# Ten tables looked up by one-hot products, 16 gathered, grams by pairs of samples

### What does this kernel compute?

```python
e = jnp.stack([tbl_0[ids[:, 0]], ..., tbl_25[ids[:, 25]]], axis=1)      # 512 x 26 x 128, float32
combined = jnp.concatenate([dense_features[:, None, :], e], axis=1)     # 512 x 27 x 128
interactions = jnp.einsum('bfd,bgd->bfg', combined, combined)           # a 27 x 27 gram of each sample
z = jnp.concatenate([dense_features, interactions[:, _TRIU_I, _TRIU_J]], axis=1)   # 128 + 351
h = jnp.concatenate([z, dense_features], axis=1)                        # 607
h = jnp.maximum(h @ W_top1 + b_top1, 0.0)                               # 512
h = jnp.maximum(h @ W_top2 + b_top2, 0.0)                               # 256
y = h @ W_top3                                                          # 1
```

### What was edited?

Tables 6, 10 and 11 join the one-hot products for all samples; the part-time lookup is gone, and 16 tables are gathered. The ids lie as three rows of 171 (with a pad word behind each), so each one-hot block is written with 513 columns; the products still read 512. XT holds four samples' values of one feature side by side (RUN), so that copies into it write runs of four. A gram matmul takes two samples (64 weight columns, 56 moving columns) and writes one half of PSUM's partitions. The grams of a whole tile lie in PSUM's four banks; the copies to Z take a whole tile (half a tile in the last), 8 per engine. The order of steps is new: nine groups of gathered rows are turned among the one-hot products, and all grams come behind these.

```diff
-ONEHOT = [5, 9, 21, 22, 2, 3, 4]
-PARTLY, PARTLY_FROM = 6, 2
+ONEHOT = [5, 9, 21, 22, 2, 3, 4, 6, 10, 11]
...
+AHEAD = 9
...
+RUN = 4
+ODD = 171
+B_ODD = 3 * ODD
+FOURS = P // (4 * RUN)
...
-    return [(0, SIDE - QUADS), (SIDE - QUADS, SIDE)] if t == LAST else [(0, SIDE)]
+    return [(0, P // 2), (P // 2, P)] if t == LAST else [(0, P)]
...
+SCHEDULE = (
+    "gram0.0 weights1 weights2 weights3 rows2.1 pairs0.0 rows2.2 parts0.0 gram1.0 one0 relu0 "
+    "pairs1.0 hidden0 parts1.0 bias0 two0 rows2.3 gram2.0 one1 relu1 pairs2.0 hidden1 bias1 two1 "
+    "rows3.0 parts2.0 rows3.1 one2 relu2 hidden2 bias2 two2 rows3.2 rows3.3 "
+    "gram3.0 gram3.1 pairs3.0 parts3.0 pairs3.1 parts3.1 one3 relu3 one4 relu4 hidden3 bias3 hidden4 two3"
+)
...
-        if 1 <= i <= len(GROUPS):
-            steps += [("rows", 0, i - 1), ("out", "rows", 0, i - 1)]
...
+        if 1 <= i <= AHEAD:
+            at = divmod(i - 1, len(GROUPS))
+            steps += [("rows", *at), ("out", "rows", *at)]
...
-        onehot_ids = [sb(f"onehot_ids{i}", [P, B], i32) for i in range(3)]
+        onehot_ids = [sb(f"onehot_ids{i}", [P, 3, ODD + 1], i32) for i in range(3)]
...
-        XT = sb("XT", [P, TILES, P, SLOTS])
+        XT = sb("XT", [P, TILES, P // RUN, SLOTS, RUN])
...
+        grams = gram.rearrange("p b n -> p (b n)").rearrange("p (b n) -> p b n", b=FOURS)[:, :, 0:RUN * 2 * COLS]
+        grams = grams.rearrange("p b (r e c) -> p b r e c", r=RUN, e=2)
...
+        def pair_block(t, x, i, j):
+
+
+            p0, p1 = part_pieces(t)[x]
+            n, b0, b1 = rows_of(j), p0 // (4 * RUN), p1 // (4 * RUN)
+            src = grams[32 * i:32 * i + n, b0:b1, :, i % 2, :].rearrange("p b r (m x) -> p x m b r", x=4)
+            dst = Z[32 * j:32 * j + n, t % 2, :, p0:p1].rearrange("p m (b i r) -> p i m b r", i=4, r=RUN)
+            return dst[:, i, :, :, :], src[:, j, :, :, :]
...
-                        nc.vector.tensor_scalar(block(onehot_dve[n % RING], i), ids_of(i),
+                        nc.vector.tensor_scalar(onehot_dve[n % RING][0:PART, :], onehot_ids[i % 3][0:PART, :, 0:ODD],
                                                 row_id[0:PART, int(r == max_rows), c:c + 1], None,
                                                 ALU.is_equal).then_inc(onehot_ready, 1)
...
-                    for q in range(QUADS):
-                        quad = XT[:, t, s0 + 4 * q:s0 + 4 * q + 4, :]
-                        last = nc.tensor.matmul(psum[:, bank + q // 4, q % 4 * P:q % 4 * P + 4 * COLS],
-                                                quad, quad[:, :, 0:COLS], start=True, stop=True)
+                    if t >= 1:
+                        pe.wait_ge(pairs_act, pairs_done(t - 1, 0))
+                        pe.wait_ge(pairs_dve, pairs_done(t - 1, 0))
+                    for b in range(p0 // (4 * RUN), p1 // (4 * RUN)):
+                        for r in range(RUN):
+                            for i in (0, 2):
+                                two = XT[:, t, 4 * b + i:4 * b + i + 2, :, r]
+                                last = nc.tensor.matmul(grams[32 * i:32 * i + 64, b, r, :, :],
+                                                        two.rearrange("d e s -> d (e s)"), two[:, :, 0:COLS],
+                                                        start=True, stop=True)
```

More of the change, by code:

```diff
@@ L44 @@
 SPREAD = 112
-ONEHOT = [5, 9, 21, 22, 2, 3, 4]
-PARTLY, PARTLY_FROM = 6, 2
-GATHERED = [f for f in range(N_TABLES) if f not in ONEHOT + [PARTLY]] + [PARTLY]
+ONEHOT = [5, 9, 21, 22, 2, 3, 4, 6, 10, 11]
+GATHERED = [f for f in range(N_TABLES) if f not in ONEHOT]
 SLOT_DENSE = 26
-SLOTS_ONEHOT = [24, 25, 19, 20, 21, 22, 23]
+SLOTS_ONEHOT = [24, 25, 16, 17, 18, 19, 20, 21, 22, 23]
 SLOTS_GATHERED = [s for s in range(F) if s not in SLOTS_ONEHOT + [SLOT_DENSE]]
@@ L56 @@
 GROUP = 4
-GROUPS = [list(range(g, min(g + GROUP, len(GATHERED)))) for g in range(0, len(GATHERED), GROUP)]
-def group(t, g):
-    return [k for k in GROUPS[g] if t < PARTLY_FROM or GATHERED[k] != PARTLY]
+GROUPS = [list(range(g, g + GROUP)) for g in range(0, len(GATHERED), GROUP)]
+AHEAD = 9
 BIAS_ROW = P - 1
@@ L151, in order @@
         steps += [("out", "onehot", i)]
-        if 1 <= i <= len(GROUPS):
-            steps += [("rows", 0, i - 1), ("out", "rows", 0, i - 1)]
[L154 to L177, removed]
+        if 1 <= i <= AHEAD:
+            at = divmod(i - 1, len(GROUPS))
+            steps += [("rows", *at), ("out", "rows", *at)]
+    for word in SCHEDULE.split():
+        name = word.rstrip("0123456789.")
+        at = [int(x) for x in word[len(name):].split(".")]
+        steps += [(name, *at)]
+        if name in ("rows", "hidden"):
+            steps += [("out", name, *at)]
     return steps
@@ L185, in tower @@
     n_onehot = len(ONEHOT)
-    rows_per_part = [tables[f].shape[0] // PART for f in ONEHOT + [PARTLY]]
+    rows_per_part = [tables[f].shape[0] // PART for f in ONEHOT]
     max_rows = max(rows_per_part)
@@ L210, in tower @@
         table_lo = [sb(f"table_lo{i}", [P, max_rows, D], f32r) for i in range(2)]
-        onehot_dve = [sb(f"onehot_dve{i}", [P, B], f32r) for i in range(RING)]
-        onehot_act = [sb(f"onehot_act{i}", [P, B], f32r) for i in range(RING_ACT)]
-        distance = sb("distance", [P, B])
+        onehot_dve = [sb(f"onehot_dve{i}", [P, B_ODD], f32r) for i in range(RING)]
+        onehot_act = [sb(f"onehot_act{i}", [P, B_ODD], f32r) for i in range(RING_ACT)]
+        distance = sb("distance", [P, B_ODD])
         Z = sb("Z", [P, 2, SOURCES, P])
@@ L219, in tower @@
         Zp = [sb(f"Z_{x}", [P, 2, CHUNKS, P], f32r) for x in "hl"]
-        denseT = [sb(f"denseT_{x}", [P, TILES, 4, SIDE], f32r) for x in "hl"]
+        denseT = [sb(f"denseT_{x}", [P, TILES, P], f32r) for x in "hl"]
         w1p = [sb(f"w1p_{x}", [P, CHUNKS, H1], f32r) for x in "hl"]
@@ L234, in tower @@
         gram, featT = psum[:, 0:4, :], psum[:, 4:6, :]
+        grams = gram.rearrange("p b n -> p (b n)").rearrange("p (b n) -> p b n", b=FOURS)[:, :, 0:RUN * 2 * COLS]
+        grams = grams.rearrange("p b (r e c) -> p b r e c", r=RUN, e=2)
         ps1 = [psum[:, 6, :]] * LAST
-        ps1 += [gram[:, 2 + half, 0:H1 // 2] for half in range(2)]
+        ps1 += [psum[:, 6, 0:H1 // 2], gram[:, 0, 0:H1 // 2]]
         ps2 = psum[:, 7, 0:H2]
@@ L278, in tower @@
         stored = sem("stored")
-        banks = [("dense",)] + [s for s in order() if s[0] in ("rows", "hidden") or s == ("onehot", n_onehot)]
+        banks = [("dense",)] + [s for s in order() if s[0] in ("rows", "hidden")]
         copied = [s[1:] for s in order() if s[0] == "out"]
-        blocks = [(i, c) for i in range(n_onehot + 1) for c in range(rows_per_part[i])]
+        blocks = [(i, c) for i in range(n_onehot) for c in range(rows_per_part[i])]
         dve_blocks = [b for b in blocks if not by_act(rows_per_part[b[0]], b[1])]
         act_blocks = [b for b in blocks if by_act(rows_per_part[b[0]], b[1])]
[L291 to L298, removed]
         def written(bank):
-            if bank[0] == "onehot" and bank[1] < n_onehot:
+            if bank[0] == "onehot":
                 return onehot_used, sum(rows_per_part[:bank[1] + 1])
@@ L318, in bank_to_XT @@
             src = featT[:, banks.index(bank) % 2, :]
             if bank[0] == "dense":
-                return XT[:, :, :, SLOT_DENSE], src.rearrange("d (t p) -> d t p", t=TILES)
+                return XT[:, :, :, SLOT_DENSE, :], src.rearrange("d (t q r) -> d t q r", t=TILES, r=RUN)
             _, t, g = bank
-            k = len(group(t, g))
+            k = GROUP
             s = SLOTS_GATHERED[GROUPS[g][0]]
-            return (XT[:, t, :, s:s + k].rearrange("d p s -> d s p"),
-                    src[:, 0:k * P].rearrange("d (s p) -> d s p", s=k))
+            return XT[:, t, :, s:s + k, :], src[:, 0:k * P].rearrange("d (s q r) -> d q s r", s=k, r=RUN)
@@ L327, in repeats_of @@
         def repeats_of(bank):
             slot = SLOT_DENSE if bank[0] == "dense" else None
-            if bank[0] == "onehot" and bank[1] < n_onehot:
+            if bank[0] == "onehot":
                 slot = SLOTS_ONEHOT[bank[1]]
[L332 to L354, removed]
+            return [(XT[:, :, :, s, :], bank_to_XT(bank)[1]) for s in REPEATS.get(slot, [])]
+        def pairs_done(t, x):
+            return PAIR_COPIES * (PARTS_UP_TO[t] + x + 1)
+        def pair_block(t, x, i, j):
[4 more added lines that the diff above has]
+            return dst[:, i, :, :, :], src[:, j, :, :, :]
@@ L368, in load_ids @@
                     sp.wait_ge(onehot_ready_act, sum(b[0] <= i - 3 for b in act_blocks))
-                sp.dma_start(onehot_ids[i % 3][:, :],
-                             ids_by_table[i:i + 1, :].to_broadcast([P, B])).then_inc(ids_loaded[i % 3], 16)
+                sp.dma_start(onehot_ids[i % 3][:, :, 0:ODD],
+                             ids_by_table[i:i + 1, :, :].to_broadcast([P, 3, ODD])).then_inc(ids_loaded[i % 3], 16)
             def load_table(i):
```

(88 more changed lines are left out.)

11 lines of the change are left out of this document (3 added, 8 removed).

### What did one profiled run look like?

How to read it: one execution, slowest core, us unless ns; L and a number is a source line. 1 busy time by engine, 2 the same in 40 slices (tenths; PEclk the granted TensorE clock), 3 DMA queues, 4 the chain that set the end, 5 groups by cost and what they waited for, 6 DMA issues and landing times. The chain is left out here.

```text
span 129.9 us, 2056 instructions
## 1 busy us (share of the span) xinstructions
PE 105.5 (81%) x618; PEld 88.4 (68%) x618; DVE 78.9 (61%) x232; ACT 88.4 (68%) x210; POOL 78.5 (60%) x78
## 2 busy tenths in 40 slices
PE   6929983959989896877689999728999898896691
PEld 6917862738668576777577899515899668885670
DVE  5189529768969660757489995670047831878502
ACT  3057599999999973999989599553058944973130
POOL 1778877887878887877778878777778600000000
PEclk9996899999999999999999999997799999999999
DMA  1799999969899612211212112112212100000000
GB/s 52 228 254 311 268 357 259 262 172 228 247 268 334 150 39 49 61 49 52 58 43 66 40 40 59 42 43 64 52 51 62 42 20 0 0 5 0 0 0 1
DMA packets 6716, 14.06 MB, mean 108 GB/s; under 512 B 2217, under 2 KB 2986, under 8 KB 6706
## 3 DMA queue, kind: packets, MB, share of 16 engines
q1 hardware_dynamic: 4338, 9.08, 25.7%
q0 software_dynamic: 2368, 4.85, 13.9%
HBM read 13.93 MB, written 0.00 MB: 107 GB/s over the span
## 5 line engine op out<-in xcount | busy, mean ns | idle before, releaser
L418 POOL DMA_INDIRECT rows<-tbl,index x74 | 78.3, 1058 | 24.6 <-issue 21.9
L557 DVE COPY Z<-psum 32x56 f32<-32x56 f32 (+1 forms) x128 | 27.7, 216 | 21.9 <-PE psum L685 18.1
L426 ACT ACTIVATE XT<-psum 128x512 f32<-128x512 f32 (+2 forms) x34 | 32.6, 1060 | 4.6 <-PE psum L661 3.6
L685 PE MATMUL psum<-XT 128*128 128x112 f32 x256 | 31.2, 276 | 5.1 <-ACT XT L426 4.0
L426 ACT ACTIVATE Z<-psum 32x56 f32<-32x56 f32 (+1 forms) x128 | 26.4, 206 | 12.9 <-PE psum L685 10.1
L685 PEld LDWEIGHTS psum<-XT 128*128 128x128 f32 x256 | 29.7, 192 | 6.8 <-ACT XT L426 5.0
L527 DVE TENSOR_SCALAR onehot_dve<-onehot_ids,row_id 125x512 fp32r<-125x512 int32 (+1 forms) x60 | 23.7, 463 | 3.3 <-DMA onehot_ids<-ids_by_table 3.2
L643 PE MATMUL psum<-onehot_dve,table_hi 125*128 125x512 f32 (+1 forms) x60 | 19.3, 394 | 6.0 <-ACT table_hi L426 5.9
L643 PE MATMUL psum<-onehot_dve,table_lo 125*128 125x512 f32 (+1 forms) x60 | 20.0, 410 | 1.4 <-DVE table_lo L502 1.3
L643 PEld LDWEIGHTS psum<-onehot_dve,table_hi 125*128 125x128 f32 x60 | 10.7, 190 | 9.0 <-ACT table_hi L426 6.7
L661 PE MATMUL psum<-ident,rows 128*128 128x128 f32 x74 | 11.7, 276 | 5.8 <-DMA rows<-tbl,index 3.0
(11 more groups left out here) (43 smaller groups left out, 83.4 us busy)
## 6 DMA issues: line engine op xcount, KB each, us to landing
tables_raw<-tbl SPq DMA_DIRECT2D x4, 560.0 KB
onehot_ids<-ids_by_table SPq DMA_DIRECT2D x8, 256.0 KB, 6.7
tables_raw<-tbl SPq DMA_DIRECT2D x4, 448.0 KB
rows<-tbl,index POOLq DMA_INDIRECT x74, 2.6
w_raw<-w_pairs SPq DMA_DIRECT2D x1, 768.0 KB, 7.1
w1d<-w_dense SPq DMA_DIRECT2D x1, 512.0 KB, 6.1
w2s<-w SPq DMA_DIRECT2D x1, 512.0 KB
tables_raw<-tbl SPq DMA_DIRECT2D x4, 65.0 KB
```

The costliest lines, as they stand in the source:

```text
L418: pool.indirect_dma_start(rows[:, t % 2, k, :], None, tables[f], bass.IndirectOffsetOnAxis(ap=index[:, t, f:f + 1], axis=0),).then_inc(gat ...
L426: return nc.scalar.activation(dst, src, ACT.Copy)
L557: nc.vector.tensor_copy(*pair_block(batch, i, j)).then_inc(pairs_dve, 1)
L685: last = nc.tensor.matmul(psum[:, bank + q // 4, q % 4 * P:q % 4 * P + 4 * COLS], quad, quad[:, :, 0:COLS], start=True, stop=True)
```

### How long did it take before?

| What | Value |
|---|---|
| time, median of 3 (lowest to highest) | 131.39 us (131.12 to 132.52) |
| profiled execution: its own time, its span | 131.73 us, 129.9 us |
| busy: TensorE, ScalarE, VectorE, GpSimd | 105.5, 88.4, 78.9, 78.5 us |
| granted TensorE clock, mean | 0.974 of full speed |
| ScalarE busy from 15 to 45 us | 9.87, 9.88, 9.84 us of each 10 |
| last tile's second layer (8 instructions), its bias | 1.89 us, 0.69 us |
| four transposes on TensorE | 0.60 us |
| first layer: from one 512-column matmul to the next | 0.23 us |
| last gram matmuls: start, span of 32 instructions | 112.51 us, 3.80 us |
| output's store issued | 128.10 us |

### Did it help?

Slower: a run takes 21.8% more time than it did.

The changed kernel took 160.08 us (median of four, 159.59 to 163.46) against 131.25 us for the kernel before on the same chip: a ratio of 1.2185, 95% interval 1.2114 to 1.2257. It is slower by 28.8 us. Executions over 1.5% longer than the fastest of their kernel are left out of the ratios and, further on, of the medians; the profiled execution of the changed kernel was one of these (163.46 us, span 161.7 us).

What follows compares the result with a forecast made beforehand. The prediction took the one-hot stage, ending near 65 us, then TensorE's work of 54 us for four tiles, as the bounds; with 6 us of waits that made 125 us, range 115 to 137.

Steps and rivals of the forecast that it cites:

- 6 us of waits: Behind the one-hot stage: waits on copies, merging and the store take 6 us, shortened by the larger copies.
- The term for the one-hot stage: One-hot stage, grown by three tables: 6.2 us a table, the seventh beginning at 41.9, the stage ending near 65 us.
- The slow case: VectorE's one-hot blocks: at twice the cost per column, 0.67 us from start to start, a table about 6.9 us.
- its way to the other side: Slow blocks (0.67 us) in all ten tables and no overlap of gram halves: stage's end at 72, time 138 us.
- then TensorE sets the pace: After the one-hot stage: TensorE bounds the time, 13.5 us per tile, 54 for four.
- The grams: TensorE's grams per tile: about 7.6 us if pairs run singly, about half if column halves overlap; 6.5 taken.
- Gathers left the path: Gather queue: 64 gathers instead of 74 end near 90 us, before the last tile needs them.
- Copies into XT: ScalarE in the one-hot stage: two copies per table, 1.12 us each, fall to about 0.7 each in runs of four.

### Why was the prediction wrong?

The forecast was 125 us (115 to 137): the one-hot stage at 6.2 us a table to an end near 65 us, then 54 us of TensorE work and 6 us of waits. Measured: 160 us. Both terms were too small.

**The main cause: all grams now stand behind ten lookups instead of seven, and VectorE writes their blocks of ones and zeros at 6.64 us a table.** The first gram matmul starts at 73.0 us instead of 49.9, which is 23.1 of the 28.8 us lost. Two parts make it, and they overlap: with 512-column blocks put back alone the first gram came at 63.3 us and the ratio to the kernel before fell from 1.2185 to about 1.14; with the three added lookups left out it came at 56.5 us and the ratio was 1.080. From 40 to 70 us VectorE was busy all the time, ScalarE for 22.4 of the 30 us.

**The term for the one-hot stage was mis-sized.** The prediction took 6.2 us a table, between a table at ScalarE's pace and one at VectorE's slowest. The slow case held in full: 513-column blocks took 745 ns, eight of them 5.33 us, which is the 0.67 us from start to start that the prediction gave only to its way to the other side. The products ended at 72.4 us; that way had said 72. The rows of the kernel before showed what was at stake, though not that it would be lost: 480 ns for 512 columns and 350 ns for 256 is half a nanosecond a column, about twice as fast as the low parts, which took 1.50 us for 1280. The Trainium skill, "VectorE: DVE Perf Modes", section "What auto-detection actually checks", says that the two-port mode needs a single source and the destination in SBUF, with outermost counts both even or equal; three rows read and one run of 513 written are neither. The traces agree: 745 ns for that shape and 482 ns for two rows of 256 in an otherwise equal kernel.

**The step that failed most was "then TensorE sets the pace": 54 us of work and 6 of waits were 85.4.** TensorE was busy for 69.1 us of these and not for 54, and idle for 16 and not for 6. Four things make up some 24 of the 31 us beyond the 54, and the 6 us of waits would hardly have covered the rest.

- The grams were taken as 6.5 us a tile, between 7.6 without and half of that with an overlap of the two column halves. They took 7.92 us for 128 instructions, 62 ns each, where the four-sample grams took 7.6 us. No overlap shows; that is 5.7 us over four tiles. The prediction's way to the other side had this term and the slow blocks right and still came to 138 us; what it lacked is in the points below.
- The waits were not small, and the clock was a term that the prediction put at nothing. ScalarE's order put the relu of one tile, which waits for the first layer, ahead of the next tile's copies of grams out of PSUM (to Z), and the copy of the turned h behind those. TensorE stood for 2.1 us in each of two tiles and then ran the second layer at the granted clock of 0.50, 3.78 us instead of 1.99. With only the order of those copies changed, on top of 512-column blocks, the stretch behind the first gram fell from 83.5 to 75.2 us; with the 513-column blocks the same edit lowered the ratio from 1.2185 to 1.1625.
- Between the first and the second tile's grams TensorE waited 3.3 us for the first tile's copies to Z: the grams of a whole tile fill all four banks, so the next tile cannot begin before they are read.
- In the last tile TensorE waited 3.5 us for the copies and the merging of the grams' second half (to 147.4 us), and was then granted 0.50 of its clock until 154 us: its 256-column matmuls followed each other in 0.21 us instead of 0.12, and the second layer took 3.25 us instead of 1.89. No run put this back; the wait was 3.5 us in every kernel with the new order of steps. Some 2 us of this point are in the profiled execution alone.

The other 7 us are in smaller pauses, such as 2.3 us for the relus and 1.8 us for copies into XT; no run takes these apart.

**What was right brought nothing.** Gathers left the path, as forecast: the last one was issued at 85.9 us, even a little ahead of the 90 forecast. But its rows were not used before 133.5 us, since the path had moved to the lookups and the TensorE work behind them. Copies into XT fell to 0.60 us, below the 0.7 forecast, on an engine that was no longer the bound. With 512-column blocks they seem to count: from 40 to 60 us TensorE was then busy for 20.0 and ScalarE for 19.4 of 20 us, and a ten-row table took 4.8 to 5.1 us instead of 5.8, about what two copies shorter by half a microsecond each would give. No run put the layout of XT back alone, nor the grams by pairs.

**What remains of the loss when both parts go back.** With 512-column blocks and the copies behind their grams together the kernel took 140.9 us, a ratio of 1.071: 19.4 us less, about the sum of the two. The rest is the first gram 11.8 us later and the stretch behind it 3.0 us shorter. In that stretch TensorE is busy for 62 of 75.2 us, where it was 65 of 78.2. Six lookups and 20 gathers on that base did no better (1.077): the products then end at 40.3 us, but the gathers end near 111 us and TensorE waits 15.7 us for rows.

**What the block's shape costs where VectorE is not the bound.** The 513-column blocks alone, in the kernel before, cost VectorE 13.5 us and made the kernel 2.0% slower (0.2 to 3.9%), some 2.7 us; the stretch behind the first gram, which waited for gathered rows there, became 4.7 us shorter. In the changed kernel they cost VectorE 19.4 us (50.9 instead of 31.5), of which some 10 show.

### What carries over to other kernels?

When work moves from one engine's queue to another's, look first at what follows: a gain that ends 48 us ahead of its use is none, and a stage that everything else waits for pays its new work in full. An access shape that slows one engine to spare another must be priced on the slowed engine first: here it lost time in both kernels, some 10 us where the slowed engine was the bound and some 2.7 where it was not. On an engine that goes through a fixed list, put a copy that frees a buffer ahead of work that still waits for another engine.

### What did the runs show of the hardware?

- GpSimd's gathers run faster beside the slower blocks: up to 75 us of the trace, 1022 ns of GpSimd each with the 513-column blocks and 1207 ns with 512. The Trainium skill, "SBUF — State Buffer", section "SBUF: two separate sides", says that a VectorE instruction in a two-port mode locks GpSimd out of the port pair it needs to write descriptors. The traces agree in direction; the price is some 0.2 us a gather here, beside VectorE instructions of 0.48 us each. No run shows the lock itself.
- The shape of three rows read and one run of 513 written slowed VectorE alone: its blocks took 745 ns instead of 482, while ScalarE's, which read the same rows, took 722 ns instead of 721.
- A matmul of 64 weight columns and 56 moving columns in float32 takes 62 ns an instruction, against 119 ns (3.80 us for 32) for 128 and 112. Half the columns on each side is half the time, and alternating between the two column halves brought no more.
- The granted clock did not change the pace of these gram matmuls: the 128 of a tile took 7.92 us in the first tile at a clock of 1.00, and 7.92 us in the second, where the clock was 0.50 for the first 3 us. Between 86.3 and 88.3 us, at 0.50, the trace has 22 of them in each microsecond, and as many between 90.3 and 92.3, at 1.00. The two tiles by windows, columns as above:

```profile
73.00:80.00 7.00, 6.96 (x116) 6.96 (x118) 1.90 (x3) 2.04 (x4) 5.35 (x6) 1.00 0.19 49
...
86.00:93.00 7.00, 7.00 (x120) 7.00 (x118) 0.96 (x3) 0.00 (x0) 0.85 (x1) 0.81 0.08 21
```

- After a pause of 2.1 us, with little work around it, TensorE was granted 0.50 of its clock from 100 to 106 us, and the second layer, unlike the grams, took 3.78 us instead of 1.99. With the copies behind their grams, and so without the pause, it took 1.99 us.
